# Four-block graph network on one core: the rows of x turned by transposing DMAs instead of TensorE, in one stage

**Trace summary.** The page is one execution under the profiler, slowest core; times in us unless marked ns, Lnnn a source line. Parts: engine busy times, 40 slices in busy tenths (PEclk is TensorE's granted clock), DMA queues, the critical chain, the costliest instruction groups (busy, mean ns, idle before and its releaser), DMA issues. The chain is left out here.

```text
span 2436.2 us, 36504 instructions
## 1 busy us (share of the span) xinstructions
PE 2259.4 (93%) x14018; PEld 1480.8 (61%) x14018; DVE 1619.0 (66%) x3135; ACT 990.5 (41%) x1709; POOL 52.2 (2%) x108
## 2 busy tenths in 40 slices
PE   4799989999998999999779999978999899999988
PEld 2344446655444555555445599878665699997645
DVE  7877555335447777789777487665443589994377
ACT  3532362332115334344322366555221467774231
POOL 0000000000000000000100000000000000000000
PEclk8899999999998999999889999998999999999999
DMA  2111153111007666564562065334000356661054
GB/s 89 46 46 68 46 165 108 42 44 57 18 1 209 158 144 170 121 170 108 159 123 66 4 234 173 109 127 149 22 33 1 114 206 229 234 211 55 33 131 112
DMA packets 208464, 264.11 MB, mean 108 GB/s; under 512 B 156887, under 2 KB 159451, under 8 KB 208170
## 3 DMA queue, kind: packets, MB, share of 16 engines
q1 hardware_dynamic: 202522, 235.14, 32.6%
q0 software_dynamic: 5776, 26.70, 3.7%
HBM read 202.72 MB, written 21.72 MB: 92 GB/s over the span
## 5 line engine op out<-in xcount | busy, mean ns | idle before, releaser
L841 ACT ACTIVATE room_logit<-room_logit,room_peak 128x1250 f32<-128x1250 f32 x200 | 268.3, 1342 | 336.9 <-DVE room_peak L915 335.8
L915 DVE CUSTOM_DVE_ANT_0 room_logit<-room_logit,room_logc 128x1250 f32<-128x1250 f32 x186 | 270.6, 1455 | 13.0 <-PEq L54 3.5
L781 PE MATMUL ps<-ident,room_logit 128*128 128x128 f32 x1430 | 193.3, 284 | 39.0 <-ACT room_logit L841 20.6
L904 DVE SCALAR_TENSOR_TENSOR room_logit<-room_s_row,room_d_most,room_s_row_fifth 128x1250 f32<-128x1250 f32 x134 | 203.2, 1517 | 12.1 <-PE ps L781 8.1
L781 PEld LDWEIGHTS ps<-ident,room_logit 128*128 128x128 f32 x1430 | 164.6, 145 | 54.3 <-ACT room_logit L841 24.9
L805 PE MATMUL ps<-feat,t3a_pt_hi 128*128 128x128 f32 x1600 | 194.7, 278 | 0.0
L805 PEld LDWEIGHTS ps<-feat,t3a_pt_hi 128*128 128x128 f32 x1600 | 188.2, 195 | 0.1
L807 PE MATMUL ps<-slots,t1a_pt_hi 128*128 128x512 f16 x400 | 152.6, 382 | 2.9 <-DVE t1a_pt_lo L931 1.9
L808 PE MATMUL ps<-slots,t1a_pt_hi 128*128 128x512 f16 x400 | 152.6, 382 | 0.0
L809 PE MATMUL ps<-slots,t1a_pt_lo 128*128 128x512 f16 x400 | 152.6, 382 | 0.0
L805 PE MATMUL ps<-feat,t2a_pt_hi 128*128 128x192 f32 x800 | 137.2, 327 | 0.0
(11 more groups left out here) (392 smaller groups left out, 4912.2 us busy)
## 6 DMA issues: line engine op xcount, KB each, us to landing
room_logc<-logc_d SPq DMA_DIRECT2D x98, 640.0 KB, 4.0
room_logc<-bare_d SPq DMA_DIRECT2D x88, 640.0 KB, 4.1
slots<-in_L_gnn_W_dram SPq DMA_DIRECT2D x42, 256.0 KB, 3.0
room_s_row<-src_rows_d SPq DMA_DIRECT2D x14, 640.0 KB, 5.3
bare_d<-logs SPq DMA_DIRECT2D x10, 640.0 KB, 2.9
logc_d<-logs SPq DMA_DIRECT2D x10, 640.0 KB, 4.2
t2a_logc<-logc_d SPq DMA_DIRECT2D x10, 640.0 KB, 4.0
slots<-in_L_gnn_W_dram SPq DMA_DIRECT2D x12, 384.0 KB, 3.5
```

The source lines that it names most:

```text
L781: mm = pe.transpose(ps[:, k * P:(k + 1) * P], self.logit[:, u % 2, k * P:(k + 1) * P], ident[:])
L841: act.activation(self.logit[:, u % 2, 0:N], self.logit[:, u % 2, 0:N], ACT.Exp, bias=self.peak[:, u % 2:u % 2 + 1], scale=-1.0, accum_out= ...
L904: v.scalar_tensor_tensor(out=self.logit[:, u % 2, 0:N], in0=self.s_row[:, r, 0:N], scalar=self.d_most[:, h, i:i + 1], in1=self.fifth_rows[ ...
L915: v.tensor_tensor_reduce(self.logit[:, u % 2, 0:N], self.logit[:, u % 2, 0:N], self.logc[slot][:, 0:N], -1.0, -2 * NO_EDGE if self.loops e ...
```

**Old kernel.**

| | before |
|---|---|
| median of 3 runs | 2438.44 us (2436.06 to 2439.56) |
| the profiled execution | 2437.97 us, span 2436.2 us |
| mean granted TensorE clock | 0.971 |
| PE busy | 2259.4 us (93%) |
| DVE busy | 1619.0 us (66%) |
| ACT busy | 990.5 us (41%) |
| the stage of the change | about 1690 to 1915 us of the span |

**Task.**

```python
# L2: two-layer GAT, then a joining layer over x and its output, added to x, then normalised
h = gat_conv(x_, ...)                                  # 4 heads of 192
h = gat_conv(h, ..., H=2, C=96)                        # out2: 1250 x 192
x = layernorm(x + (concat([x, h], axis=1) @ Wu + bu))  # Wu: 960 x 768
# L3: first layer of the next GAT
h = (x @ W1.T).reshape(n, 8, 128)                      # W1: 1024 x 768
a_src = einsum('nhc,hc->nh', h, att_src)               # and a_dst: 16 more columns
```

**Change tried.** The joining layer (`join`) and the linear layer (`lin`) get `by_dma = 6` blocks. For these, ScalarE makes a float16 copy of the row of x as it stands (`act_row`), VectorE the rest (`v_row`), both into the part of `feat4` in which this tile's result is stored later, and SyncE issues two transposing DMAs from there into `xt_hi` and `xt_lo` (`sp_row`). The products wait for the DMAs' semaphores. TensorE turns only the columns of out2 (two blocks per tile). The order on the engines moves with it: ScalarE splits the linear layer's row ahead of the evictions, and SyncE issues the next attention's log loads behind the last row.

```diff
--- before.py
+++ after.py
...
             def __init__(self, ctx, name, banks, K, F, S, heads=0, relu=False, bias_row=None, natural=0, turned=0,
-                         w_in_xt=False):
+                         w_in_xt=False, by_dma=0, halves=None):
                 self.name, self.banks, self.K, self.F, self.S, self.heads, self.relu = name, banks, K, F, S, heads, relu
                 self.blocks = [(a, min(a + P, K)) for a in range(0, K, P)]
                 self.KT = len(self.blocks)
                 self.groups = [(k, min(k + 4, self.KT)) for k in range(0, self.KT, 4)]
                 self.XG = len(self.groups)
+
+                self.by_dma, self.halves = by_dma, halves
+                self.row_groups = [(k, min(k + 4, self.KT)) for k in range(by_dma, self.KT, 4)]
+                self.RG = len(self.row_groups)
+                if by_dma:
+                    self.row_high, self.row_low = sem(f"{name}_row_high"), sem(f"{name}_row_low")
+                    self.hi_in, self.lo_in = ([sem(f"{name}_{half}_in{r}") for r in range(2)] for half in ("hi", "lo"))
                 W = F + S
...
                 self.at[n, g] = use
-                ka, kz = self.groups[g]
+                ka, kz = self.row_groups[g]
                 for k in range(ka, kz):
                     a, z = self.blocks[k]
                     at = TURN_X * BANK + (k - ka) * P
                     mm = pe.transpose(ps[0:z - a, at:at + P], row(a, z), ident[:])
                 mm.then_inc(self.turned, 1)
 
+
+            def row_in(self, half, n):
+                return half[n % 2], 16 * (n // 2 + 1)
+
+            def act_row(self, act, n, row):
+                act.activation(self.halves(n)[0], row, ACT.Relu if self.relu else ACT.Copy).then_inc(self.row_high, 1)
+
+            def v_row(self, v, n, row):
+                y_hi, y_lo = self.halves(n)
+                v.wait_ge(self.row_high, n + 1)
+                if self.relu:
+                    v.scalar_tensor_tensor(out=y_lo, in0=row, scalar=0.0, in1=y_hi, op0=ALU.max,
+                                           op1=ALU.subtract).then_inc(self.row_low, 1)
+                else:
+                    v.tensor_tensor(y_lo, row, y_hi, ALU.subtract).then_inc(self.row_low, 1)
+
+            def sp_row(self, sp, n):
+                if n >= 2:
+                    sp.wait_ge(self.summed, self.NC * (n - 1))
+                elif n == 0 and self.turned_ring:
+                    sp.wait_ge(self.a_summed, self.FT)
+                sp.wait_ge(self.row_high, n + 1)
+                sp.dma_start_transpose(out=self.xt_hi[:, n % 2, 0:self.by_dma], in_=self.halves(n)[0]
+                                       ).then_inc(self.hi_in[n % 2], 16)
+                sp.wait_ge(self.row_low, n + 1)
+                sp.dma_start_transpose(out=self.xt_lo[:, n % 2, 0:self.by_dma], in_=self.halves(n)[1]
+                                       ).then_inc(self.lo_in[n % 2], 16)
+
             def parts(self, g):
-                ka, kz = self.groups[g]
+                ka, kz = self.row_groups[g]
                 whole = [k for k in range(ka, kz) if self.blocks[k][1] - self.blocks[k][0] == P]
...
                     act.wait_ge(self.summed, self.NC * (n - 1))
-                act.wait_ge(self.turned, self.XG * n + g + 1)
+                act.wait_ge(self.turned, self.RG * n + g + 1)
                 for rows, a, z, of in self.parts(g):
...
             def v_split(self, v, n, g):
-                v.wait_ge(self.high, self.XG * n + g + 1)
+                v.wait_ge(self.high, self.RG * n + g + 1)
                 for rows, a, z, of in self.parts(g):
...
                     if c == 0:
-                        pe.wait_ge(self.banks.x_taken, self.at[n, self.XG - 1])
+                        if self.by_dma:
+                            pe.wait_ge(*self.row_in(self.hi_in, n))
+                            pe.wait_ge(*self.row_in(self.lo_in, n))
+                        if self.RG:
+                            pe.wait_ge(self.banks.x_taken, self.at[n, self.RG - 1])
                         if n == 0:
...
                 banks = Banks("g7")
-                join = Projection(ctx, "l2c", banks, K, D, 0, bias_row=ins["L2_gnn_bu"], natural=2)
-                lin = Projection(ctx, "l3a", banks, D, H4 * C4, 2 * H4, heads=H4, turned=2, w_in_xt=True)
+
+                halves = [(feat4[:, n].bitcast(F16)[:, 0:D], feat4[:, n].bitcast(F16)[:, D:2 * D]) for n in range(T)]
+                join = Projection(ctx, "l2c", banks, K, D, 0, bias_row=ins["L2_gnn_bu"], natural=2, by_dma=D // P,
+                                  halves=lambda n: halves[n])
+                lin = Projection(ctx, "l3a", banks, D, H4 * C4, 2 * H4, heads=H4, turned=2, w_in_xt=True, by_dma=D // P,
+                                 halves=lambda n: halves[n])
                 norm = RowNorm(ctx, "n3", x)
...
                     def _(sp):
+                        def turn_rows(s):
+                            n = s - LAST_HEAD
+                            if 0 <= n - 1 < T:
+                                join.sp_row(sp, n - 1)
+                            if 0 <= n - 3 < T:
+                                lin.sp_row(sp, n - 3)
+
                         for k in range(2):
...
                                     lin.sp_turned(sp, ins["L3_gnn_W1"], f + 2)
+                            turn_rows(u)
+                        for u in range(U, U + 3):
+                            turn_rows(u)
                         nxt.load_logs(sp)
...
                     def _(pe):
-                        def join_row(n):
-                            return lambda a, z_: x[:, n, a:z_] if a < D else out2[:, n, a - D:z_ - D]
-
-                        def turn_join(n, g):
+                        def turn_join(n):
                             if 0 <= n < T:
-                                if g == join.XG - 1:
-                                    pe.wait_ge(att.acc_free, LAST_HEAD + n + 1)
-                                join.pe_turn(pe, n, g, join_row(n))
+                                pe.wait_ge(att.acc_free, LAST_HEAD + n + 1)
+                                join.pe_turn(pe, n, 0, lambda a, z_: out2[:, n, a - D:z_ - D])
 
                         def joins(n, c):
                             if 0 <= n < T:
                                 if n == 0 and c == 0:
                                     pe.wait_ge(ones_set, 4)
                                 join.pe_products(pe, n, [c])
-
-                        def turn_row(n, g):
-                            if 0 <= n < T:
-                                pe.wait_ge(norm.normed, n + 1)
-                                lin.pe_turn(pe, n, g, lambda a, z_: x[:, n, a:z_])
 
...
                             n = s - LAST_HEAD
-                            turn_join(n - 1, 0)
                             products(n - 4, 0)
                             if 0 <= n - 4 < T:
-                                lin.pe_products(pe, n - 4, [1], between=lambda: turn_join(n - 1, 1), at=lin.KT // 2)
+                                lin.pe_products(pe, n - 4, [1], between=lambda: turn_join(n - 1), at=lin.KT // 2)
                             else:
-                                turn_join(n - 1, 1)
+                                turn_join(n - 1)
                             products(n - 4, 2)
-                            turn_row(n - 3, 0)
                             joins(n - 2, 0)
-                            turn_row(n - 3, 1)
                             joins(n - 2, 1)
...
                     def _(act):
-                        def take_join(n, g):
+                        def take_join(n):
                             if 0 <= n < T:
-                                join.act_high(act, n, g)
-
-                        def take_row(n, g):
+                                join.act_high(act, n, 0)
+
+                        def join_row(n):
                             if 0 <= n < T:
-                                lin.act_high(act, n, g)
+                                join.act_row(act, n, x[:, n])
+
+                        def row(n):
+                            if 0 <= n < T:
+                                act.wait_ge(norm.normed, n + 1)
+                                lin.act_row(act, n, x[:, n])
 
...
                             n = s - LAST_HEAD
-                            take_join(n - 1, 0)
+                            join_row(n - 1)
                             att.exps(act, s + 2)
+                            row(n - 3)
                             out(n - 4, 0)
-                            take_join(n - 1, 1)
+                            take_join(n - 1)
                             out(n - 4, 1)
                             out(n - 4, 2)
-                            take_row(n - 3, 0)
-                            take_row(n - 3, 1)
                             if 0 <= n - 2 < T:
...
                     def _(v):
-                        def split_join(n, g):
+                        def split_join(n):
```

(19 more changed lines are left out.)

**After the run.** New time over old: 0.9919, so faster.

The changed kernel takes 2419.44 us (median of 4, 2418.95 to 2419.97) against 2439.0 us: ratio 0.9919, 95% interval 0.9904 to 0.9933, 19.6 us faster. The forecast was 2429.5 us, so the direction held and the size was half of what came. The profiled execution took 2419.97 us, its span is 2418.2 us.

What follows compares the result with a forecast made beforehand. TensorE was taken to bound the stretch, busy 34.3 of 35 us. The terms 8 + 0.4 + 1.5 - 1 made about 9 us faster: 2429.5 us, between 2423 and 2436.

Steps and rivals of the forecast that it cites:

- the first steps: Start of the joining layer, where TensorE isn't yet full: removed turns give back less, minus 1 us.
- the last row: At the drain, copy and subtraction of some 0.75 us each and a 4.4 us landing: products start at 1904, 1.5 us gained.
- The full steps: Per tile, six joining turns worth 0.66 us and the linear layer's last two 0.22 us: 0.88 us on about nine tiles, 8 us.
- the linear layer's first four turns: Worth nothing in a full step, as the product behind waits for feat's eviction; 0.4 us in the one step without it.
- a landing of 4.4 us: Time for the last row's transposes to land, taken from the wider transposes of the last layer.
- The rival: SyncE's four transposes a step land late, TensorE waits 1.8 us per tile on ten tiles: about 2447 us; slower 0.09.

**Why the prediction was wrong in size and right in direction.**

The main cause of the outcome: in the first steps of the joining, TensorE no longer waits for the one PSUM bank that every group of turned rows went through. Of the 21.4 us by which the stage became shorter, 13.2 us came there. With the DMAs for only four of the twenty row turnings, those of these first steps, the kernel was already 10.8 us faster (2427.58 us), of 19.6 us. With TensorE only made to wait for that bank again in the changed kernel, and no turn added, it took 2431.61 us, 12.2 us more; with 76 turns put back, and no wait for the bank, it took 2424.23 us, 4.8 us more.

**The step that failed.** The prediction took 1 us off for the first steps, on the ground that TensorE wasn't yet full there and its turns so worth less. Eight steps of 0.88 us and 1.5 us for the last row made up 8.5 of its 8.9 us; about 0.4 us was left for the head, from the end of the last weight block to the first linear product. The head gave 13.2 us: it took 29.8 us instead of 43.0 us. The ground was the wrong way round. TensorE wasn't full there because it waited 6.95 us, in four pieces of 1.5 to 2.3 us, for ScalarE and VectorE to empty the turning bank, and the rows turned by DMA don't pass through that bank. The prediction took this idle time for slack, in which a turn less brings little, when the change took away its cause.

**How the 13.2 us divide.** Read from the traces before and after: TensorE's waits in the head fell from 7.7 us (6.95 us for the bank, 0.75 us for the weights) to 1.5 us (0.84 us for the weights, 0.69 us for the attention's result), which is 6.2 us. 28 turns of 0.11 us left it, 3.1 us. 3.9 us remain, and the granted clock from 1690 to 1733 us rose from 0.84 to 0.96. The experiments agree in size. The waits alone, put back, made the head 11.0 us longer, 6.75 us of it waiting and 4.2 us a lower clock. 22 of the 28 turns, put back without a wait, made it 2.2 us longer. That 11.0 and 2.2 come to just 13.2 us is partly luck: six turns (0.7 us) are in neither, and the waits put back were 1.13, 1.04 and 4.58 us where there had been 1.51, 1.51, 2.32 and 1.61 us.

That the waits bring the low clock with them is shown both ways: with waits and no turns the granted clock from 1690 to 1733 us was 0.84, the same as before the change, and with turns and no waits for the bank it was 0.96, the same as after. Behind the wait of 4.58 us twelve products of 512 columns stood 0.43 us apart, against 0.22 us at full clock (2.4 GHz): half the pace, the 1.2 GHz level. The Trainium skill (TensorE: Matmul & The Clock Gate, "What's actually happening") puts it as "the default state is throttled, and activity releases the throttle"; the rows of this case agree, as the granted clock was 0.78 in the stretch with that wait and 1.00 without it. Not every wait did it: behind the one of 1.04 us the clock stayed at 1.00.

**The full steps were right.** The prediction took 0.88 us per tile, from 0.11 us per turn, and said that the linear layer's first four turns would give nothing, as the wait for the eviction behind them would grow. A full step became 0.98 us shorter (21.48 to 20.50 us), and that wait grew from 0.34 to 0.78 us, by the 0.44 us of the four turns (the prediction had put it at 0.9 us). With the other eight turns of a step put back, a step took 21.36 us: 0.86 us, 0.11 us each. Over the eight steps from the first to the ninth linear tile it came to 6.3 us, where 7.0 us were due, mostly because one late step became longer, as told below.

**The last row was right in size and wrong in its mechanism.** It was to gain 1.5 us and gained 1.9 us (11.97 to 10.06 us from the ninth tile's first product to the tenth's). The prediction saw the way of the row itself as the limit: a copy, a subtraction and a landing of 4.4 us. It isn't, before or after. Before, TensorE worked on the ninth tile until 1901.97 us, though the tenth row had been normalised at 1897.7 us; then it turned that row and waited 1.56 us for the turning bank between its two groups. After, it goes from the ninth tile's products (until 1884.8 us) over the turns of the scores straight to the tenth's at 1885.75 us, and waits for no transpose. What went is the 1.56 us wait and the six turns (0.66 us), less a new wait of 0.48 us, told below. The landing was mis-sized too, 2.8 us where 4.4 us had been taken over from transposes of 1280 columns instead of 768, but that cost nothing. That the two sizes came out alike is luck.

Missed was a cost of the new order on ScalarE: it copies the row as soon as that is normalised and evicts the scores only then, so the second product of the eighth and ninth tiles waits 0.48 us. The step between those two tiles is 0.43 us longer than before (17.86 against 17.43 us). The rows on ScalarE and TensorE after the change:

```profile
1862.08 0.84 ACT L1252 ACTIVATE feat<-x 128x768 f16<-128x768 f32 x1 [1.54 <-DVE x L1422]
1862.83 0.17 ACT L1345 ACTIVATE scores<-ps 128x16 f32<-128x16 f32 x1
...
1863.05 0.39 PE L1333 MATMUL ps<-l3a_w_hi,l3a_xt_hi 128*128 128x512 f16 x1 [0.48 <-ACT scores L1345]
```

**The rival didn't come up.** Four transposes a step might have landed late beside the log loads, with TensorE waiting 1.8 us per tile. No wait of TensorE for a transpose shows in the stage; they landed in 2.8 us.

**What stays open.** The stage became 21.4 us shorter in the profiles, the time 19.6 us and the span 18.0 us. In the profiles 1.6 us of the difference lie ahead of the stage and 1.7 us behind it, where executions differ by up to some us, and no run here explains it. How the clock's part would divide over the four waits of the kernel before isn't shown, as the waits put back were others. The split of the gain rests on one profile of each kernel. A kernel with a second turning bank and the turns left on TensorE, which would show how much of the 13.2 us needs no DMA, wasn't run. When only one of the two layers was moved, the gains in the first steps (5.9 and 3.6 us) added up to 3.7 us less than both together; one remaining wait of 3.67 us shows in the first case, three of 5.3 us in the second, but part of it comes from the order in which VectorE empties the bank in those mixed kernels, which wasn't varied.

**What to carry to other kernels.**

Before a stretch in which the bounding engine isn't full is written off as slack, look at what ends each of its waits: if it is the buffer that the change empties, the whole round trip (here TensorE, ScalarE, VectorE and back, 1.5 to 2.3 us) goes, not only the engine's own 0.11 us per instruction. Add what a lower clock costs behind such waits; here it was 4.2 us for 6.75 us of waits, none of it behind a wait of 1.04 us. Before a row's latency is taken as the limit of a last step, look at what the engine does while the row is on its way. And an instruction in front of a wait that stays is worth nothing: what it hid shows instead.

**What the runs showed of the hardware that was not expected.**

A transposing DMA of 128 x 768 float16 within SBUF landed in 2.8 us (at most 3.2 us), while SyncE was taken for 1.2 to 1.3 us by each, and forty of them added 32,000 packets to the program's 208,000 without a wait of TensorE for one. The low clock behind short waits was the other thing: behind a wait of 1.13 us the same work took 6.41 instead of 4.84 us, and behind one of 4.58 us 10.58 instead of 7.97 us.
